# Last node stage of a graph network: ScalarE normalises three tiles ahead instead of two

**Profile.** How to read it: one execution, slowest core, us unless ns; L and a number is a source line. 1 busy time by engine, 2 the same in 40 slices (tenths; PEclk the granted TensorE clock), 3 DMA queues, 4 the chain that set the end, 5 groups by cost and what they waited for, 6 DMA issues and landing times.

```text
span 1444.2 us, 26185 instructions
## 1 busy us (share of the span) xinstructions
PE 1219.2 (84%) x6332; PEld 619.4 (43%) x6333; DVE 993.8 (69%) x2163; ACT 808.3 (56%) x1417; POOL 850.8 (59%) x725
## 2 busy tenths in 40 slices
PE   5998988898989949999999999994555299999997
PEld 4544444444444425555555444441221044444443
DVE  8888888886777714888886666662666256666663
ACT  3565666556666622444443555552666167777775
POOL 0144444444666543777777466654687457777776
PEclk9999999999999979999999999997878699999999
DMA  8756666686888765787788677775799737777772
GB/s 277 249 195 217 202 201 213 208 280 148 165 158 167 133 142 175 235 249 244 239 247 252 132 128 128 135 113 97 162 206 207 161 108 236 218 219 221 227 232 86
DMA packets 120984, 274.77 MB, mean 190 GB/s; under 512 B 12945, under 2 KB 12945, under 8 KB 120927
## 3 DMA queue, kind: packets, MB, share of 16 engines
q1 hardware_dynamic: 90462, 202.50, 44.0%
q0 software_dynamic: 30464, 71.58, 27.9%
HBM read 152.37 MB, written 121.66 MB: 190 GB/s over the span
## 4 chain that ended last, share of the span: by engine, by line
PE 29%; issue 20%; POOL 15%; DMA 12%; DVE 11%; ACT 9%; DVEq 1%; ACTq 1%; SPq 1%; POOLq 1%
PE psZ L1400 19%; DMA acc<-edge_ring,index 5%; PE psT L1438 4%; ACT act L834 4%; POOL rel_w L755 4%; POOL gring L755 4%; DMA acc<-oring 3%; DVE edge_ring L1185 3%; POOL acc L738 2%; POOL combined L654 2%; PE psZ L1484 2%; DMA xring<-acc,edge_ring 2%; ACT edge_ring L808 2%; PE psT L1472 2%; DVE oring L1259 1%
## 5 line engine op out<-in xcount | busy, mean ns | idle before, releaser
L1400 PE MATMUL psZ<-node_w,actT 128*128 128x512 f16 x2880 | 671.3, 384 | 23.6 <-DVE actT L1218 16.2
L1400 PEld LDWEIGHTS psZ<-node_w,actT 128*128 128x128 f16 x2880 | 281.8, 99 | 324.6 <-issue 31.5
L793 ACT ACTIVATE actT<-psT 128x512 f16<-128x512 f32 x336 | 199.3, 593 | 295.9 <-PE psT L1438 271.8
L1218 DVE TENSOR_TENSOR actT<-psT,actT 128x512 f16<-128x512 f32 x256 | 176.2, 688 | 240.1 <-ACT actT L793 239.5
L1400 PE MATMUL psZ<-rel_w,actT 128*128 x1152 | 268.0, 383 | 18.9 <-ACT edge_ring L868 15.0
L629 POOL DMA_INDIRECT acc<-edge_ring,index x96 | 159.1, 1657 | 144.0 <-DMA acc<-edge_ring,index 70.6
L1400 PEld LDWEIGHTS psZ<-rel_w,actT 128*128 128x128 f16 x1152 | 111.1, 98 | 138.5 <-issue 28.8
L654 POOL TENSOR_TENSOR combined<-edge_ring 128x512 f32<-128x512 f32 x64 | 81.3, 1270 | 120.1 <-DVE edge_ring L1185 120.1
L1185 DVE SCALAR_TENSOR_TENSOR edge_ring<-basis,comp,edge_ring 128x512 f32<-128x512 f32 x128 | 139.0, 1126 | 10.1 <-ACT edge_ring L808 9.9
L868 ACT ACTIVATE edge_ring<-psZ 128x512 f32<-128x512 f32 x96 | 57.3, 597 | 139.2 <-PE psZ L1484 93.1
L660 POOL TENSOR_TENSOR rel_w<-combined,rel_w 128x512 f32 x64 | 74.1, 1158 | 53.9 <-ACT rel_w L815 53.8
(11 more groups left out here) (174 smaller groups left out, 1888.5 us busy)
## 6 DMA issues: line engine op xcount, KB each, us to landing
rel_w<-acc SPq DMA_DIRECT2D x60, 516.0 KB, 4.4
acc<-zeros SPq DMA_DIRECT2D x41, 516.0 KB, 4.8
acc<-oring SPq DMA_DIRECT2D x40, 516.0 KB, 5.4
acc<-oring SPq DMA_DIRECT2D x40, 512.0 KB, 2.8
xring<-acc SPq DMA_DIRECT2D x40, 512.0 KB
xring<-in_x SPq DMA_DIRECT2D x40, 448.0 KB
gring<-in_x SPq DMA_DIRECT2D x40, 448.0 KB
gring<-acc SPq DMA_DIRECT2D x20, 516.0 KB, 5.2
```

Of the source, the lines that this page charges most:

```text
L793: sc.activation(actT[:, k % 2, 0, :], psT[:, k % 2, :], ACT.Relu if pp is C else ACT.Copy)\
L1218: ins = v.tensor_tensor(actT[:, s, 1, :], psT[:, s, :], actT[:, s, 0, :], ALU.subtract)
L1400: last = pe.matmul(psZ[:, k % ZS, :], actT[:, s, part, c * P:(c + 1) * P], weights(half, c), start=(c == 0 and part == 0 and half == 0), s ...
```

**Timings so far.**

| | before |
|---|---|
| median of 3 runs | 1441.88 us (1439.6 to 1446.27) |
| the profiled execution | 1445.94 us, span 1444.2 us |
| busy TensorE / VectorE / GpSimd / ScalarE | 1219.2 (84%) / 993.8 (69%) / 850.8 (59%) / 808.3 (56%) us |
| largest part of the chain that ended last | TensorE, 29% of the span |
| moved by DMA | 274.77 MB, mean 190 GB/s |

**Computes.**

```python
h = jnp.maximum(_layernorm(x), 0.0)          # relu of the layer norm
x = x + _L0_gnn_ref(h, ...)                  # 8 relations, 4 bases, two layers
h = jnp.maximum(_layernorm(x), 0.0)
# _L1_gnn_ref: self loops added to the 5,000 edges
h2 = h @ W.T + b
out = relu(segment_sum(dis[row] * dis[col] * h2[row], col))
x = x + out
```

**Change tried.** In Z, ScalarE normalises tile t+3 in step t where it normalised tile t+2. The other node passes keep 2. The parity of the half of a loaded pair (`j`) is now written with the lead, and the same lead picks the buffer, the ring slot and the value of the wait on `shift`. The wait on `joined` keeps its form, a - 1, of the tile `a` that is now one further.

```diff
                 if inside(t + 1, NT):
                     split_high(pp, t + 1, k + 1)
-                a = t + 2
+                lead = 3 if pp is Z else 2
+                a = t + lead
                 if pp.ln0 is not None and inside(a, NT):
-                    c = (k + 2) % U
-                    q, j = (k + 2) % pp.unroll // GT, k % GT
+                    c = (k + lead) % U
+                    q, j = (k + lead) % pp.unroll // GT, (k + lead) % GT
                     if j == 0:
-                        sc.wait_ge(shift, pp.unit0 + i * (pp.unroll // GT) + (k + 2) // GT + 1)
+                        sc.wait_ge(shift, pp.unit0 + i * (pp.unroll // GT) + (k + lead) // GT + 1)
                     if pp is not Z:
                         wait(sc, turned, pp.tile0 + a - 1)
                     elif isinstance(a, int) and a < 2:
                         sc.wait_ge(rows_lo, 2 * ET + EC)
                     else:
                         sc.wait_ge(joined, a - 1)
                     sc.activation(act[:, c % 2, :], pp.x[q][:, j, 0:D], ACT.Relu, ...)
```

**Effect.** Change in run time: -2.4%.

| | before | after |
|---|---|---|
| median | 1443.66 us (4 runs, 1439.6 to 1446.27) | 1408.62 us (4 runs, 1407.34 to 1411.51) |
| ratio, 95% interval | | 0.9757 (0.974 to 0.9775), 35.0 us less |
| profiled execution, span | 1444.2 us | 1405.4 us |
| Z, from its first join to the end of the span | 293.2 us | 257.7 us |
| start of transposes to start of transposes, mean of 48 tiles of the loop | 3.51 us | 3.03 us |

Z, the last node stage, alone accounts for 35.5 us. The other 3.3 us between the two spans lie ahead of it, in stages with unchanged instructions: over the six profiles of this study the first join of Z started between 1144.9 and 1151.7 us, in no relation to the edits.

What follows compares the result with a forecast made beforehand. A ring of waits was taken to bound the last node stage, then TensorE. Some 77 tiles gaining 0.28 to 0.48 us (22 to 37 us), plus about 2 us at the first tiles; 29 us taken: 1413 us, range 1404 to 1430 us.

Steps and rivals of the forecast that it cites:

- the ring: Last node stage: split, normalisation, join and transposes run in series within one tile's period, 3.50 us; no engine is full.
- the normalisation's place behind the split's wait: ScalarE, last node stage: normalises only after the split that waits for the transposes; moving it lets the join run a period earlier.
- the next limit: Last node stage after the change: TensorE bounds; the second node stage runs the same work at 3.02 us a tile.
- the gain per tile: Last node stage: some 77 tiles gain between 0.28 us (stage average) and 0.48 us (best period), 22 to 37 us.
- The gain at the stage's head: First tiles of the last node stage: a normalisation and a join in series fall away, about 2 us.
- closing additions of `x`: Last round, GpSimd: its closing additions lag ScalarE's less, which may hold some tiles back; no size given.
- a lower granted clock under a denser TensorE: Last node stage: at granted clock 0.85, 3.02 us become 3.55, 77 tiles lose 0.05 us each, about 1446 us.
- data arriving late: Last node stage: late data would give the whole gain back; no separate size given.
- the 245 forecast: Last node stage: data traffic of 221 GB/s would become about 245, what the second node stage moves.

**Why the prediction was right, and where it was too careful.**

Main cause: before the change, ScalarE, GpSimd and TensorE handed each tile of the last node stage around a closed ring of 3.50 us, and TensorE, which needs 3.03 us a tile, stood in it and waited. ScalarE's normalisation of the next tile stood behind a split that waits for the current transposes; the join waits for the normalisation, the next transposes for the join. The change put that normalisation a step earlier, and the mean period (from the start of one tile's transposes to the next tile's, over the 48 tiles of the stage's loop) fell from 3.51 to 3.03 us; the kernel's time fell by 35.0 us, to 1408.62 us.

- That the ring and not an engine bounded the stage was right. With a third of the stage's matmuls left out of the old kernel (those with the low part of the weights) its period stayed 3.50 us. With GpSimd's join left out for a quarter of the columns, the join took 1.01 us instead of 1.28 and the period fell by the same 0.27 us.
- That the normalisation's place behind the split's wait closed the ring was right. With the old lead of two tiles and only the normalisation put ahead of the split in ScalarE's order, the kernel took 1407.25 us, the changed kernel 1408.62 us. The third tile of distance is not needed.
- That TensorE would be the next limit was right. After the change twelve matmuls fill the 2.59 us from their start to the next transposes (12 x 0.216 us), and leaving a third of them out now shortens the stage by 17.9 us in the profile, where before the change it shortened it by 2.1 us. The busy share would not have told: TensorE shows 50.0 of 50 us in the changed kernel, but also 49.8 of 50 in the old kernel with the shorter join, which still lost 0.2 us a tile to the ring.
- The term that was mis-sized is the gain per tile. It was put between 0.28 us, from the average of the second node stage, and 0.48 us, from that stage's best period, and 29 us were taken from about the middle of 22 to 37 us for 77 tiles. The best period was the right one: the loop ran at 3.02 to 3.03 us for every tile, so that 48 tiles gave (3.51 - 3.03) x 48 = 23 us. The old period of 3.50 us, though, held for the loop alone: in the written-out tiles at both ends it was 3.40 and 3.44 us on average, so that these 29 gained about 0.37 and 0.41 us each, 10 us together once the 1.0 us that one tile lost (below) is taken off. All 77 at 0.48 us would have been too much. The average of 3.20 us belonged to another stage with waits of its own (TensorE idled 0.34 us for VectorE's split there), and did not limit this one. Four rows of the kernel before show these readings: that wait, two transposes ahead of the loop, 3.40 us apart, and matmuls in the loop.

```profile
641.74 2.76 PE L1400 MATMUL psZ<-node_w,actT 128*128 128x512 f16 x12 [0.34 <-DVE actT L1215]
...
1168.36 0.66 PE L1438 MATMUL psT<-ident,gring 128*128 128x128 f32 x4
...
1171.76 0.66 PE L1438 MATMUL psT<-ident,gring 128*128 128x128 f32 x4 [0.15 <-POOL gring L755]
...
1251.91 2.75 PE L1400 MATMUL psZ<-node_w,actT 128*128 128x512 f16 x12
```

- The gain at the stage's head, where a normalisation and a join no longer run in series, was put at 2 us and measured 2.2 us.
- In the last round GpSimd's closing additions of `x` were said to hold some tiles back: two of them held one tile, by 1.0 us. This was read from the trace and not tested by itself.
- The ways to a slower kernel, a lower granted clock under a denser TensorE or data arriving late, did not come about: the granted clock stayed 1.00 with TensorE full, and the transfers went to 257 GB/s, more than the 245 forecast, with no engine waiting for them.

Also, TensorE's idle time as the profile of the old kernel shows it (0.25 us a tile, by modelled ends) was half of what could be gained (0.47 us). From start to start it reads right: the matmuls began at 1251.91, twelve of them at 0.216 us would have let the transposes begin at 1254.50, and they began at 1254.92; the other 0.05 us is the gap between transposes and matmuls, 0.49 us where the transposes waited and 0.44 us where they did not.

**What to carry to other kernels.**

When no engine is full and each waits a little for another, follow one tile around: add the start-to-start times of the legs, and if they add up to the period, the stage is a ring. Then look for the instruction that stands behind a wait it does not need; here, moving it ahead of that wait in its engine's program order was enough, and cost no buffer. For what is left afterwards, take the best period of the same instructions elsewhere in the trace, and size a gain by start times, not by shown idle time.

**What the runs showed of the hardware.**

- VectorE's two-column operations with two operands in SBUF do not run beside GpSimd's additions of 512 (or 384) columns: they took 0.14 to 0.16 us when undisturbed. In the last stage of the six profiles 192 of them took longer, up to 1.27 us; every one had begun during such an addition and ended with it to within 0.03 us. Who comes first matters: in the kernel with only the order swapped, 19 began within 0.03 us of an addition and kept 0.14 to 0.16 us, and the addition took 1.29 to 1.32 us. In the changed kernel with 8 matmuls a tile, TensorE idled 2.04 us behind two delayed ones. The Trainium skill (SBUF — State Buffer, "Who interferes with whom") states that the port pair which the two engines share is an exclusive lock, and that a VectorE instruction with two SBUF inputs contends with a GpSimd instruction that reads SBUF; the traces agree. In the changed kernel the first of the two operations averages 0.57 us in the loop and the second 0.16 us; no wait of TensorE came of it there.
- Idle time of 1.10 us before each tile's transposes left the granted clock at 1.00 (the old kernel with 8 matmuls a tile), while a single pause of 2.04 us was followed by a granted clock of 0.50, 1.2 GHz (the changed kernel with 8 matmuls a tile), and 50 us with such pauses averaged 0.93. The 8 matmuls behind that pause took 3.16 us instead of 1.89, so an uneven TensorE lost more here than its pauses.
